# Attention layer on eight cores: half of the first stacks are picked by TensorE instead of the DMA queue, and TensorE adds the triangle to masked scores in the opening

## The chip, the cores and the metric

The kernel runs on the 8 cores of one Trainium2 chip. Two cores share one of 4 batch elements and take turns by tiles of 128 rows, so that each core computes 1024 of 2048 rows. The cores do not exchange data. The metric is the device time in microseconds of the slowest core.

## The reference

One pre-norm transformer layer in float32, x of 4 x 2048 x 256, 16 heads of 16:

```python
qkv = layernorm(x) @ W_attn + b_attn
scores = einsum('bhqd,bhkd->bhqk', q, k) * 0.25      # causal: later keys are -inf
x = x + softmax(scores) @ v (heads joined) @ W_proj + b_proj
h = layernorm(x) @ W_fc' + gate * (... v.T @ fast_b.T @ u.T)   # W_fc' ternary weights times a scale
x = x + (relu(h) ** 2) @ W_proj'                     # 256 -> 1024 -> 256
```

## The kernel before, in words

**Stage 1 (build_qkv).** Four chunks of 512 rows are normalised, transposed and multiplied by W_attn. Each product is kept as a high and a low part (`parts`, two fp32r tiles of 128 x 512, written by ScalarE at L951 and VectorE at L889), since one fp32r product is not exact enough. `parts` lies in the room that the probabilities (`probs`) take later.

**Stacks.** Attention works on stacks: in partitions 0 to 47 lie three terms of 16 rows of a head (high or low part, by `Q_PART` and `K_PART`), in partitions 64 to 111 those of a second head, with marks (mask rows) and the row maxima below each. So one matmul over 56 or 58 rows gives the exact product with the mask in it. `self.early` (ks01, qs01) holds the stacks of units 0 and 1 (a unit is 4 heads), `sh.later` (ks23, qs23) those of units 2 and 3. A stack is filled from `parts` by `load_stacks`: six DMAs of 128 KB per entry of `LOADS` (L701), 12 entries, all issued by SyncE on one queue. Entries 0 to 5 serve the first chunk of queries (`("q", 0)`, `("k", 0)`, `("k", 1)` for units (0, 1), then for units (2, 3)); 6 to 11 serve the second. The marks come from DRAM (`load_k_marks`, `load_q_marks`, L713 and L722).

**Stage 2 (build_attention).** A task is a unit and a chunk of 512 queries, 8 tasks. Before a task's exponentials its row maxima must be known. An item (`MAXES`) is one slot of two PSUM banks, filled by TensorE (`form_max`, L1393) and read by VectorE (`reduce_max`). Of five items of a diagonal block one is "plain" (one maximum over 1024 columns, L1198), three are "window" (a fused add of the triangle and maximum on each 512 columns, L1205, twice) and one is "mixed" (L1205 twice on 256 columns, L1209 once). There are two slots, so TensorE is at most two items ahead. When a task's items are done, its maxima are turned (`turn_max`, L1377), copied by ScalarE (`take_rows`, L1152) and stored into the q stack by two DMAs (`store_rows`, L1053).

The order of the whole stage is one list, `plan()`, which every engine walks. The first 28 items (`OPENING`) stand before any exponential: the opening. Items 0 to 19 are of units 0 and 1, items 20 to 27 of unit 2. In the opening TensorE has matmuls without use (`fill`, L347: `ITEM_FILLS` = 2 after each item, `ROW_FILLS` = 6 before each `turn_max`, `LAST_FILLS` = 16 at its end). Then come the scores (L1409), exponentials (L1142) and values (L1436), with the remaining items between them; `ps_s` is a ring of three banks, counted by `RING_USES`. The first scores of a task wait for its stored maxima (`rows_in`).

Where the change sits, stage 2 of SyncE reads:

```python
for load in LOADS[3:6]:
    load_stacks(sp, sh, load)
for what, x in PLAN:
    if what == "rows":
        store_rows(x)
        for load in AFTER_ROWS.get(x, []):   # {0: LOADS[8], LOADS[9]; 1: LOADS[10:12]}
            load_stacks(sp, sh, load)
```

and item 20 on TensorE waits for `stack_in` of those loads and for `late_marks`.

**Stage 3 (build_mlp)** is the feed-forward part. The change does not touch it.

## Time and profile before

| | us |
|---|---|
| median of 3 runs | 380.49 (379.78, 380.49, 403.85) |
| the profiled execution | 376.63 |
| its span, slowest core (core 3) | 374.9 |
| spans of cores 0 to 7 | 369.4, 371.3, 371.9, 374.9, 373.3, 363.9, 366.6, 374.6 |
| stage 1 on core 3 | 0 to about 51 |
| opening on core 3 (items 0 to 27) | 53.9 to 109.0 |
| scores and values | 109.0 to about 317 |
| feed-forward part | to 374.9 |

The span is from the first to the last instruction of a core; the execution's own time has 1.7 us around it. A timeline row gives start, length, engine, line and operation of one instruction or of several merged (x8). In brackets stands how long the engine sat idle before it and who released it.
### The profile page before, as it was taken

What the parts mean: (1) busy time and instruction counts of PE and PEld (TensorE: products, weight loads), DVE (VectorE), ACT (ScalarE), POOL (GpSimd) and SP (SyncE); (2) the same over time, 40 slices, a digit from 0 to 9 for tenths busy, and PEclk for the clock granted to TensorE, in tenths of its full rate; (3) what the DMA queues carried; (4) which work ended last, traced back from release to release, by engine and by line L of the source; (5) the groups of instructions that cost most, each with busy time, mean ns of one, the idle gap of its engine ahead of it and who ended that gap; (6) DMA issues with size and microseconds to landing.
All of it is one profiled execution on the core that took longest, in us unless ns stands there. A gap on an engine that the chain in (4) does not pass through costs nothing.

```text
span 374.9 us, 7102 instructions; the slowest of 8 cores (363.9 to 374.9 us)
## 1 busy us (share of the span) xinstructions
PE 335.5 (90%) x2761; PEld 196.7 (52%) x2761; DVE 286.5 (76%) x628; ACT 216.1 (58%) x396; POOL 60.3 (16%) x72
## 2 busy tenths in 40 slices
PE   7598989931999999999999999999999997959995
PEld 2487864520555544454345444444444455839884
DVE  4869849950667799999999999999497835465742
ACT  6663320000025688888888888888875755552570
POOL 5000000000001011210001001000146110272290
PEclk9799999985795799999999999999999999898999
DMA  7869999987292000010000000400174000130101
GB/s 176 194 89 122 135 136 137 104 138 139 53 136 37 1 32 3 31 32 4 30 3 3 31 1 4 123 32 3 23 195 153 0 2 3 49 93 3 56 0 58
DMA packets 19846, 24.00 MB, mean 64 GB/s; under 512 B 6216, under 2 KB 12200, under 8 KB 19652
## 3 DMA queue, kind: packets, MB, share of 16 engines
q1 hardware_dynamic: 19812, 23.54, 33.6%
q8 instruction: 22, 0.36, 0.4%
q14 instruction: 12, 0.10, 0.1%
HBM read 10.57 MB, written 3.33 MB: 37 GB/s over the span
## 4 chain that ended last, share of the span: by engine, by line
PE 62%; DVE 13%; DMA 12%; SPq 6%; ACT 3%; issue 2%; POOLq 1%; POOL 0%; DVEq 0%; ACTq 0%
PE ps_acc L1436 19%; PE ps_s L1409 15%; PE ps_m L1393 9%; DMA ks<-probs 6%; SPq L701 4%; PE ps_acc L347 3%; DMA r_in<-r_scr 2%; DMA w_qkv_in<-in_L_attn_W_attn 2%; PE ps_acc L1692 2%; DVE sums_masked L1205 2%; DVE maxes L1198 2%; DVE xn_t L580 1%; DVE probs L889 1%; PE ps_s L1692 1%; PE ps_m L1468 1%
## 5 line engine op out<-in xcount | busy, mean ns | idle before, releaser
L1142 ACT ACTIVATE probs<-ps_s 128x512 f32<-128x512 f32 x288 | 155.5, 596 | 52.2 <-PE ps_s L1409 48.6
L1198 DVE TENSOR_REDUCE maxes<-ps_m 128x2 f32<-128x1024 f32 x80 | 96.7, 1220 | 19.4 <-PE ps_m L1393 18.8
L1436 PE MATMUL ps_acc<-probs,vs 128*32 128x256 f32 (+1 forms) x1280 | 93.7, 376 | 2.3 <-ACT acc_sb L1165 1.9
L1393 PE MATMUL ps_m<-ks,qs 56*128 56x512 f32 (+3 forms) x416 | 67.7, 369 | 17.1 <-DMA ks<-probs 14.2
L1205 DVE CUSTOM_DVE_ANT_0 sums_masked<-ps_m,window 128x512 f32<-128x512 f32 (+1 forms) x128 | 73.2, 620 | 10.4 <-PE ps_m L1393 8.9
L1409 PE MATMUL ps_s<-qs,ks 58*128 58x512 f32 (+3 forms) x384 | 77.5, 422 | 0.0
L1409 PEld LDWEIGHTS ps_s<-qs,ks 58*128 58x128 f32 x384 | 36.5, 190 | 54.5 <-ACT probs L1142 47.6
L1113 POOL TENSOR_SCALAR_AFFINE_SELECT probs<-probs 128x512 f32<-128x512 f32 x32 | 20.9, 665 | 266.0 <-ACT probs L1142 266.0
L1393 PEld LDWEIGHTS ps_m<-ks,qs 56*128 56x128 f32 x416 | 38.7, 195 | 32.2 <-issue 18.4
L1436 PEld LDWEIGHTS ps_acc<-probs,vs 128*32 128x32 f32 x1280 | 27.0, 109 | 38.8 <-issue 24.5
L1152 ACT CAST max_rows<-ps_s 32x128 fp32r<-32x128 f32 x8 | 2.0, 247 | 50.0 <-PE ps_s L1377 49.9
L1595 POOL TENSOR_TENSOR hid<-square,hid 128x512 fp32r<-128x512 f32 x16 | 24.0, 1522 | 28.1 <-DVE square L1606 24.1
L347 PE MATMUL ps_acc<-w_o 128*128 128x512 f32 x82 | 28.2, 454 | 0.0
L1606 DVE TENSOR_TENSOR square<-relu 128x512 f32<-128x512 f32 x12 | 13.1, 1095 | 7.0 <-ACT relu L1665 6.5
L347 PEld LDWEIGHTS ps_acc<-w_o 128*128 128x128 f32 x82 | 14.2, 202 | 6.8 <-issue 3.5
L227 PE MATMUL ps_qk<-xn_t,w_qkv 128*128 128x512 f32 x24 | 10.9, 453 | 4.8 <-DVE xn_t L580 4.8
L1665 ACT ACTIVATE relu<-ps_s 128x512 f32<-128x512 f32 x16 | 9.5, 596 | 8.2 <-PE ps_s L229 6.7
L228 PE MATMUL ps_s<-mxn_t,w 128*128 128x512 f32 x32 | 12.6, 395 | 0.0
L227 PE MATMUL ps_s<-mxn_t,w 128*128 128x512 f32 x32 | 12.6, 395 | 0.0
L229 PE MATMUL ps_s<-mxn_t,w 128*128 128x512 f32 x32 | 12.6, 395 | 0.0
L951 ACT ACTIVATE probs<-ps_qk,b_qk 128x512 fp32r<-128x512 f32 x12 | 8.0, 684 | 8.0 <-PE ps_qk L229 8.0
L889 DVE SCALAR_TENSOR_TENSOR probs<-ps_qk,b_qk,probs 128x512 fp32r<-128x512 f32 x12 | 8.4, 746 | 4.3 <-ACT probs L951 4.3
(144 smaller groups left out, 393.1 us busy)
## 6 DMA issues: line engine op xcount, KB each, us to landing
ks<-probs SPq DMA_DIRECT2D x48, 128.0 KB, 13.4
qs<-probs SPq DMA_DIRECT2D x24, 128.0 KB, 10.4
x<-in_x SPq DMA_DIRECT2D x4, 512.0 KB, 8.1
o_scr<-acc_sb SPq DMA_DIRECT2D x8, 256.0 KB, 2.3
ks<-k_marks_scr SPq DMA_DIRECT2D x4, 320.0 KB
latent<-in_L_ffn_w_fc SPq DMA_DIRECT2D x1, 1024.0 KB, 6.3
mx<-in_x SPq DMA_DIRECT2D x2, 512.0 KB, 8.2
o_in<-o_scr SPq DMA_DIRECT2D x4, 256.0 KB
```

Source lines behind the costliest of these rows:

```text
L227: pe.matmul(out, sh, mh, start=start, stop=False)
L347: pe.matmul(bank, w_o[:, 0, 0, 0:P], w_o[:, 0].rearrange("p k d -> p (k d)"), start=True, stop=True, skip_group_check=True)
L701: sp.dma_start(dst.bitcast(F32), tile[r * P // 2:(r + 1) * P // 2, part].bitcast(F32)).then_inc(sh.stack_in[stack_of(load)], 16)
L1113: pool.affine_select(out=tile, in_=tile, compare_op=ALU.is_ge, fill=0.0, base=0, pattern=[[0, GH], [1, P]], channel_multiplier=-1).then_in ...
L1142: act.activation(probs[:, s % RING, bank], ps_s[:, use % BANKS], ACT.Exp).then_inc(ring_taken, 1)
L1198: last = dve.tensor_reduce(most[:, :, p, t, spot], ps_m[:, 2 * slot:2 * slot + 2], AX.X, ALU.max)
L1205: last = dve.tensor_tensor_reduce(sums_masked[:, use % SLOTS, r, 0:width], ps_m[:, 2 * slot + r, 0:width], window[:, windowed(t):windowed( ...
L1393: last = pe.matmul(ps_m[:, 2 * slot + r, col:col + width], stacks.q[c][rows, stacks.at(u, p), tt * P:(tt + 1) * P], stacks.k[rows, stacks. ...
L1409: last = pe.matmul(ps_s[:, place, col:col + width], stacks.k[rows, stacks.at(u, p), j * P:(j + 1) * P], stacks.q[c][rows, stacks.at(u, p), ...
L1436: last = pe.matmul(ps_acc[h * VW:(h + 1) * VW, q0 + a - col:q0 + b - col], vs[:, j, GH * u + h], probs[:, s % RING, h, a:b], start=(s in T ...
L1595: pool.tensor_tensor(hid[:, 1, m], square[:, m], hid[:, 0, m].bitcast(F32), ALU.subtract).then_inc(low_done, 1)
L1606: dve.tensor_tensor(square[:, m], relu[:, m], relu[:, m], ALU.mult).then_inc(dve_squared, 1)
```

## The change

1. `LOADS[3:6]` (the stacks of units 2 and 3 for the first chunk of queries, 18 DMAs) are no longer issued. `LOADS[8:12]` take their place in SyncE's queue, all 24 DMAs ahead of `store_rows(0)`.
2. Twelve events "turn" (three loads by `GH` = 4) are put behind items 0 to 11 in the plan. For each, TensorE multiplies `parts` (high, then low) by a 0/1 matrix `turner` into a bank of the `ps_s` ring, and ScalarE copies 2 x 48 partitions from it into the later stacks. Item 20 waits for the last of these copies in place of `stack_in`.
3. ScalarE builds `turner` in stage 1 behind the first chunk: seven instructions. It takes the place of `w_qkv_in`; a spacer keeps the room.
4. In the opening TensorE adds the triangle to each item that is not plain: two matmuls of 128 columns. VectorE takes one maximum over 1024 columns for every item.
5. Fills: two less one for a turn and less one for a triangle.
6. `Q_PART` goes from 0, 1, 0 to 1, 0, 0 (which term is the low part; same number of products).

```diff
-Q_PART = [0, 1, 0]
+Q_PART = [1, 0, 0]
...
+TURNS = (1 + SHARERS) * GH
+def masked_by_pe(y):
+    return y < OPENING and MAXES[y][1][0] != "plain"
...
-    got = [event for y in range(by[0]) for event in max_events(y)]
+    got = [event for y in range(by[0]) for event in max_events(y) + [("turn", y)] * (y < TURNS)]
...
-AFTER_ROWS = {0: [LOADS[8], LOADS[9]], 1: LOADS[10:12]}
+TURNED = [(load, y) for load in LOADS[3:6] for y in range(GH)]
...
+def turner_of(sh, what, part, y):
+    first = TURN_FROM[what, part]
+    return sh.turner[:, first:first + 2 * GH].rearrange("p g (d y) -> p y (g d)", y=GH)[:, y]
...
+            def build_turner():
+                act.wait_ge(weights_split, 1)
+                halves = [keep["ident"][:, r * ROW:(r + 1) * ROW].rearrange("p (o s) -> p o s", o=1) for r in range(2)]
+                act.activation(sh.turner[:, 0:TURNER_GROUPS], halves[0].to_broadcast([P, TURNER_GROUPS, ROW]), ACT.Copy,
+                               scale=0.0).then_inc(sh.turner_set, 1)
+                act.wait_ge(sh.turner_set, 1)
+                for (first, end), r in TURNER_ONES:
+                    act.copy(sh.turner[:, first:end], halves[r].to_broadcast([P, end - first, ROW]))
+                act.copy(sh.turner[:, IDENT_GROUP:TRIANGLE_GROUP], keep["ident"][:].rearrange("p (g s) -> p g s", s=ROW))
...
-            for load in LOADS[3:6]:
+            for load in LOADS[8:12]:
                 load_stacks(sp, sh, load)
...
                     store_rows(x)
-                    for load in AFTER_ROWS.get(x, []):
-                        load_stacks(sp, sh, load)
...
+            def take_turned(i):
+                (what, c, units), y = TURNED[i]
+                use = RING_USES["turn", i]
+                act.wait_ge(ring_filled, use + 1)
+                for r in range(2):
+                    rows = slice(ROW * r, ROW * r + TERMS)
+                    dst = sh.later.q[c][rows, y] if what == "q" else sh.later.k[rows, y, c * CH:(c + 1) * CH]
+                    last = act.copy(dst, ps_s[rows, use % BANKS])
+                last.then_inc(ring_taken, 1)
...
-                if kind == "plain":
+                if masked_by_pe(y) and kind == "mixed":
+                    spots = most[:].rearrange("q r p t i -> q r p (t i)")[:, :, p, 0:2 * SPOTS + 2:2 * SPOTS + 1]
+                    halves = ps_m[:, 2 * slot:2 * slot + 2].rearrange("q r (h s) -> q r h s", h=2)
+                    last = dve.tensor_reduce(spots, halves, AX.X, ALU.max)
+                elif kind == "plain" or masked_by_pe(y):
                     last = dve.tensor_reduce(most[:, :, p, t, spot], ps_m[:, 2 * slot:2 * slot + 2], AX.X, ALU.max)
...
+            def turn_part(i):
+                load, y = TURNED[i]
+                n, m = source_of(load)
+                bank = await_bank(RING_USES["turn", i])
...
+                for part in range(PARTS):
+                    last = pe.matmul(ps_s[:, bank], turner_of(sh, load[0], part, y), sh.parts[n][:, tiles_of(n).index(m), part],
+                                     start=(part == 0), stop=(part == PARTS - 1), skip_group_check=True)
+                last.then_inc(ring_filled, 1)
...
                 if y in MAX_START:
-                    pe.wait_ge(stack_in[stack_for(u, c)], 16 * STACK)
+                    if stack_for(u, c) in stack_in:
+                        pe.wait_ge(stack_in[stack_for(u, c)], 16 * STACK)
+                    else:
+                        pe.wait_ge(ring_taken, RING_USES["turn", TURNS - 1] + 1)
...
+                if masked_by_pe(y):
+                    t = pieces[0][1]
+                    for r in range(2):
+                        last = pe.matmul(ps_m[:, 2 * slot + r, t * P:(t + 1) * P],
+                                         sh.turner[:, IDENT_GROUP:TRIANGLE_GROUP].rearrange("p g s -> p (g s)"),
+                                         sh.turner[:, TRIANGLE_GROUP:TURNER_END].rearrange("p g s -> p (g s)"), start=False,
+                                         stop=True, skip_group_check=True)
...
-                        fill(pe, keep["w_o"], ps_acc[:], ITEM_FILLS if x + 1 < OPENING else LAST_FILLS)
+                        fill(pe, keep["w_o"], ps_acc[:], LAST_FILLS if x + 1 == OPENING else ITEM_FILLS - (x < TURNS) - masked_by_pe(x))
```

How the change moves instructions. TensorE, items 0 to 2, before (`ps_acc<-w_o` is a fill, ks01 and qs01 are the early stacks):

```order
L347 MATMUL ps_s<-w_o 128x512 x8
L1393 MATMUL ps_m<-ks01,qs01_0 128x512 x2
L347 MATMUL ps_acc<-w_o 128x512 x2
L1393 MATMUL ps_m<-ks01,qs01_0 128x512 x2
L347 MATMUL ps_acc<-w_o 128x512 x2
L1393 MATMUL ps_m<-ks01,qs01_0 128x256 x4
```

and the same place in the change:

```order
L355 MATMUL ps_s<-w_o 128x512 x8
L1479 MATMUL ps_m<-ks01,qs01_0 128x512 x2
L355 MATMUL ps_acc<-w_o 128x512
L1446 MATMUL ps_s<-parts,turner 128x512 x2
L1479 MATMUL ps_m<-ks01,qs01_0 128x512 x2
L1485 MATMUL ps_m<-turner 128x128 x2
L1446 MATMUL ps_s<-parts,turner 128x512 x2
L1479 MATMUL ps_m<-ks01,qs01_0 128x256 x4
```

A masked item of the first twelve has no fill any more; two matmuls on `turner` for the triangle and two for the turn stand in their place.

SyncE's queue from the later marks on, before:

```order
L713 DMA ks<-k_marks_scr 10x4x2048 x2
L722 DMA qs_0<-q_marks_scr 8x4x512 x2
L722 DMA qs_1<-q_marks_scr 8x4x512 x2
L701 DMA qs_0<-probs 16x4x512 x6
L701 DMA ks<-probs 16x4x512 x12
L1053 DMA qs_0<-max_rows 2x8x128 x2
L701 DMA ks<-probs 16x4x512 x6
L701 DMA qs_1<-probs 16x4x512 x6
```

and in the change:

```order
L742 DMA ks<-k_marks_scr 10x4x2048 x2
L751 DMA qs_0<-q_marks_scr 8x4x512 x2
L751 DMA qs_1<-q_marks_scr 8x4x512 x2
L730 DMA ks<-parts 16x4x512 x6
L730 DMA qs_1<-parts 16x4x512 x6
L730 DMA ks<-parts 16x4x512 x12
L1101 DMA qs_0<-max_rows 2x8x128 x8
```

The first stored maxima now stand behind 24 stack loads where they stood behind 18, and the two groups of loads behind stored maxima are gone.

## Rows read from the trace of the kernel before

**Rows 1.** The page: the span, and busy time with share of each engine.

```profile
span 374.9 us, 7102 instructions; the slowest of 8 cores (363.9 to 374.9 us)
...
PE 335.5 (90%) x2761; PEld 196.7 (52%) x2761; DVE 286.5 (76%) x628; ACT 216.1 (58%) x396; POOL 60.3 (16%) x72
```

**Rows 2.** Spans of the cores with their granted clock, core 7.

```profile
core 7: 374.6 us, clock 0.936
```

**Rows 3.** Timeline of core 3, TensorE, opening: start, length, operation, idle before.

```profile
53.88 0.50 PE L1393 MATMUL ps_m<-ks,qs 56*128 56x512 f32 x2 [1.32 <-DMA qs<-q_marks_scr]
54.31 0.73 PE L347 MATMUL ps_acc<-w_o 128*128 128x512 f32 x2
54.98 0.50 PE L1393 MATMUL ps_m<-ks,qs 56*128 56x512 f32 x2
...
92.77 0.79 PE L1393 MATMUL ps_m<-ks,qs 56*128 56x512 f32 x2 [14.15 <-DMA ks<-probs]
...
94.64 0.79 PE L1393 MATMUL ps_m<-ks,qs 56*128 56x512 f32 x2
...
105.09 3.93 PE L347 MATMUL ps_acc<-w_o 128*128 128x512 f32 x16
108.95 0.51 PE L1409 MATMUL ps_s<-qs,ks 58*128 58x512 f32 x2
```

**Rows 4.** Timeline of core 3, VectorE, first items of the opening.

```profile
54.53 1.23 DVE L1198 TENSOR_REDUCE maxes<-ps_m 128x2 f32<-128x1024 f32 x1 [3.04 <-PE ps_m L1393]
55.67 0.68 DVE L1205 CUSTOM_DVE_ANT_0 sums_masked<-ps_m,window 128x512 f32<-128x512 f32 x1
...
59.34 0.42 DVE L1205 CUSTOM_DVE_ANT_0 sums_masked<-ps_m,window 128x256 f32<-128x256 f32 x1
...
60.63 1.22 DVE L1198 TENSOR_REDUCE maxes<-ps_m 128x2 f32<-128x1024 f32 x1
```

**Rows 5.** Windows of core 3: busy us (instructions), clock, DMA share, GB/s.

```profile
60.00:70.00 10.00, 9.64 (x45) 5.17 (x46) 9.93 (x30) 0.00 (x0) 0.00 (x0) 1.00 1.01 125
...
82.00:86.00 4.00, 0.00 (x0) 0.00 (x0) 0.00 (x0) 0.00 (x0) 0.00 (x0) 0.50 0.98 158
...
110.00:114.00 4.00, 3.01 (x16) 1.35 (x13) 3.93 (x14) 3.22 (x8) 0.63 (x1) 0.82 1.06 123
...
122.00:126.00 4.00, 4.00 (x30) 1.94 (x30) 2.10 (x8) 2.17 (x4) 0.00 (x0) 0.50 0.00 0
```

**Rows 6.** Timeline of core 3, ScalarE, stage 1.

```profile
28.29 0.69 ACT L951 ACTIVATE probs<-ps_qk,b_qk 128x512 fp32r<-128x512 f32 x1 [0.29 <-PE ps_qk L229]
...
31.25 1.08 ACT L572 CAST xn_t<-ps_t 128x512 fp32r<-128x512 f32 x2 [0.91 <-PE ps_t L979]
...
41.36 1.06 ACT L572 CAST xn_t<-ps_t 128x512 fp32r<-128x512 f32 x2
```

**Rows 7.** Timeline of core 3, issues of SyncE's queue.

```profile
50.74 0.75 SPq L713 DMA_DIRECT2D ks<-k_marks_scr  x2
...
53.54 3.81 SPq L701 DMA_DIRECT2D qs<-probs  x6
...
71.91 2.50 SPq L1053 DMA_DIRECT2D qs<-max_rows  x2
```

**Rows 8.** L701 on core 3 in two windows: issue times; then least, median, greatest time to landing.

```profile
L701 SPq DMA_DIRECT2D qs<-probs x6: 559/594/644, 53.5 to 56.8; - x6
...
DMA to landing us min/median/max: 5.0/11.2/17.3
...
L701 SPq DMA_DIRECT2D ks<-probs x4: 580/916/1343, 76.6 to 79.5; - x4
...
DMA to landing us min/median/max: 14.0/15.8/16.4
```

**Rows 9.** Timeline of core 7, TensorE: the first item and the first scores.

```profile
54.46 0.50 PE L1393 MATMUL ps_m<-ks,qs 56*128 56x512 f32 x2
...
111.00 0.51 PE L1409 MATMUL ps_s<-qs,ks 58*128 58x512 f32 x2
```

More of the change, by code:

```diff
@@ L202, in plan @@
     return got
-RING_USES = {event: i for i, event in enumerate(event for event in plan() if event[0] in ("bank", "rows"))}
+RING_USES = {event: i for i, event in enumerate(event for event in plan() if event[0] in ("bank", "rows", "turn"))}
 def banks_taken(s):
@@ L606, in __init__ @@
         self.early = Stacks(t, [0, 1], "left")
+        with ExitStack() as room:
+            self.w_qkv_in = Tensors(nc, room, sems).sb("w_qkv_in", [P, KD, 3 * DIM], side="right")
+        self.turner = t.sb("turner", [P, KD * 3 * DIM // ROW, ROW], F32R, side="right")
+        self.turner_set = t.sem("turner_set")
+        with ExitStack() as room:
+            all_parts = Tensors(nc, room, sems).sb("parts", [P, RING * GH * CH], F32R)
         self.probs = t.sb("probs", [P, RING, GH, CH])
@@ L685, with source_of @@
 STACK = (1 + SHARERS) * len(PLACES)
+def source_of(load):
+    what, c, units = load
+    n, m = (SHARERS * c, 0) if what == "q" else (c, KD)
+    return n, m + units[0] // 2
+def turner_of(sh, what, part, y):
+    first = TURN_FROM[what, part]
+    return sh.turner[:, first:first + 2 * GH].rearrange("p g (d y) -> p y (g d)", y=GH)[:, y]
 def load_stacks(sp, sh, load):
@@ L920, in set_values @@
                                 ones[:].rearrange("p (o e) -> p o e", o=1).to_broadcast([P, (end - first) * HEADS, VW]))
+            def build_turner():
[7 more added lines that the diff above has]
+                act.copy(sh.turner[:, IDENT_GROUP:TRIANGLE_GROUP], keep["ident"][:].rearrange("p (g s) -> p g s", s=ROW))
+                act.wait_ge(sh.window_set, 1)
+                last = act.copy(sh.turner[:, TRIANGLE_GROUP:TURNER_END],
+                                keep["window"][:, (TT - 1) * P:TT * P].rearrange("p (g s) -> p g s", s=ROW))
+                last.then_inc(sh.turner_set, 1)
             act.wait_ge(ones_set, 1)
@@ L956, in body @@
                     norm.take_root(act, n + 2)
+                if n == 0:
+                    build_turner()
             over_chunks(act, body)
@@ L1169, in scalar @@
                     exponentials(*x)
+                elif what == "turn":
+                    take_turned(x)
                 elif what == "rows":
```

24 lines of the change are left out of this document (17 added, 7 removed).

## The prediction

> **What bounds the kernel now.** I read the page first: TensorE is busy for 335.5 of 374.9 us, no other engine is near [rows 1]. So a change pays where TensorE stands still or runs at the lower clock. The waits and TensorE's timeline name the place. At 53.88 the opening starts; the item at 92.77 (item 20, the first on the later stacks) follows 14.15 us of idle time, released by the DMA of the stacks [rows 3]. This wait comes once and is the largest of TensorE. It costs more than its length: the windows show clock 1.00 in the opening before it, 0.50 inside it [rows 5], and an item after it takes 1.87 us (92.77 to 94.64) where 1.10 us did before (53.88 to 54.98) [rows 3]. VectorE is the pace inside the opening: 9.93 busy of 10 us from 60 to 70, beside TensorE's 9.64 of 10 us with fills [rows 5]. The first scores start at 108.95 [rows 3]. From there on the plan is the same in both kernels, so I take the whole gain or loss as the move of this point. A second dip of the clock comes 4 us after the first scores: 0.82 from 110 to 114, where TensorE is busy 3.01 of 4 us, and still 0.50 from 122 to 126 [rows 5]. The same instructions stand there after the change, so I leave it in.
>
> **The change, part by part.** All sums are for core 3.
>
> *The wait at item 20.* The 18 loads it waited for are gone. What it waits for now is (a) ScalarE's last turned copy, (b) the late marks. For (a): item 11's turn is over at about 70, see below, and item 20 comes near 80. For (b): the marks are issued from 50.74 to 53.5, ahead of the loads issued from 53.54 to 56.8 [rows 7, 8], of which none landed later than 17.3 us after its issue, so by 74.1 [rows 8]. The marks' own landing stands in no row. If the queue keeps its order they are in at least 6 us early. I cost this wait at nothing; its cover is that order.
>
> *Items 0 to 11.* An item's own matmuls take 0.43 us (53.88 to 54.31) and two fills with the switches around them 0.67 us (54.31 to 54.98) [rows 3]. A turn is two matmuls of 128 x 512 like two fills: 0.67. Its weights are read with a stride, which no row shows; bounds are 0.67 and twice that. The triangle is two matmuls of 128 columns: 256 columns at the rate of the item (0.43 for 1024) make 0.11, and at the price of one item's whole set 0.43; I take 0.2, nearer to the lower end since columns are what is paid. Of the twelve, nine are masked: 0.43 + 0.2 + 0.67 = 1.30 us. Three are plain with one fill (half of 0.67): 1.43. Together 9 x 1.30 + 3 x 1.43 = 16.0 us. ScalarE's two copies of a turn are like the two casts of 512 columns in 1.06 us [rows 6], under 1.30, and the ring of three banks gives it slack. VectorE takes one maximum each, 1.14 (54.53 to 55.67) [rows 4], also under 1.30. So TensorE is the pace here: item 12 starts at 53.9 + 16.0 = 69.9.
>
> *Items 12 to 27.* TensorE needs 0.43 + 0.2 + one fill 0.33 = 0.96 us for a masked item and 1.10 for a plain one, VectorE 1.14 for each. Before, VectorE paid 1.22 for a window item (six fused halves from 55.67 to 59.34, 0.61 each) and 1.29 for a mixed one (59.34 to 60.63) [rows 4]: 0.08 and 0.15 saved. VectorE is the pace: 15 x 1.14 = 17.1 us from item 12 to item 27. The two `turn_max` places have six extra fills each (16 take 3.86 us from 105.09 to 108.95 [rows 3], so six take 1.45) and a transpose; the second slot covers about a third of it: 1.2 us each, 2.4 together.
>
> *End of the opening.* Item 27's own matmuls 0.6 us and 16 fills 3.9 us: 69.9 + 17.1 + 2.4 + 0.6 + 3.9 = 93.9. Against 108.95 that is 15.0 us earlier. The parts: the 14.15 us wait, about 2.5 us of low clock behind it (three items at 0.77 more), some 2 us less VectorE work, less about 2 to 4 us that the turns cost.
>
> *The first scores' own wait.* `store_rows(0)` is queued behind all 24 loads now. Before, SyncE issued it at 71.91 behind 18 loads [rows 7], and six more loads had gone out by 79.5 + 0.6; the last four of these landed 14.0 to 16.4 us after issue, up to 95.9 [rows 8]. The same six are now ahead of the stored maxima, issued 2.5 us earlier, so the maxima go out at about 78. A transfer as small as this may land soon or behind its predecessors: bounds 84 and 96. With 93.9 on the other side the wait is 0 to 2.1 us; I take 0.6. The same queue carries `store_rows(1)` behind them, due only with the second task.
>
> The Trainium skill ("DMA: Bandwidth & Descriptors", section "Queues, rings and completion order") says that on each DMA engine descriptors are consumed in ring order, while a DMA that is split over fewer engines may complete before an earlier wide one. By ring order alone the first scores would start at 96 and the time be 1.5 us above my number; the spread of landings in rows 8 (5.0 to 17.3 us in one group) fits engines that are unequally far.
>
> *ScalarE in stage 1.* `turner` is 1856 columns in seven instructions; at 0.53 us per 512 columns [rows 6] that is 1.9 us, some 2.3 with the wait between. It comes before 28.29 and pushes that activation to about 30.2; the idle 0.29, more between, and 0.91 before 31.25 [rows 6] take it up but for 0.2 us. That lands on the chain only if VectorE's next use is due at once; I take 0. Without that cover it would be at most 2.3.
>
> *Sum.* First scores on core 3 at 94.5 in place of 108.95: 14.4 us less, span 360.5. Core 7 starts its opening 0.6 us later and has its first scores at 111.00 [rows 9], span 374.6 [rows 2]; the same 40.6 us from its first item at 54.46 give 95.1, and by the late end of the queue's bound 97.5, so 358.7 to 361.1. Cores 3 and 7 are the slowest two; I take 361.0 for the slowest core, 13.9 us less than 374.9. The profiled execution took 376.6 and would take 362.7. The median of the runs shown is 380.5, 3.9 us (1%) above it; I give the number against the median: 380.5 - 13.9 = **366.6**. Two per cent of it, 7.6 us, is about what a measurement of this kernel can tell from no change.
>
> **The rivals.**
>
> *A. The turned items are dearer.* Strided weights at twice the price add 0.67 x 12 = 8 us, copies of 1.5 us per item on ScalarE add 2.4. For it: no row shows either. Against: the weight load runs beside the matmul before it. Gain 6 to 12 us, time 368.5 to 374.5.
>
> *B. The queue decides the first scores.* If the 24 loads ahead of the stored maxima keep the slowest engines 2 to 4 us beyond the 95.9 of rows 8, the scores start at 98 to 100. That takes 3.5 to 5.5 us off the gain: time 370 to 372. Against: six loads fewer are in the queue by then, at about 1 us of issue each.
>
> *C. Slower: the clock falls in the opening.* Of the 54 fills between the items 33 are gone, and TensorE waits for a bank of the ring at each turn. The row 110 to 114 shows what such waits do: busy 3.01 of 4 us, clock 0.82, then 0.50 for over 10 us though it is busy all the time [rows 5]. At the lower clock (an item with its fills 1.87 against 1.10 us) the twelve turned items take 2.15 us, the others 1.65, the fills at the end 6.9: 53.9 + 25.8 + 26.4 + 5.6 + 7.5 = 119.2, 10 us later than now: 391. It turns into a loss from about 17 of 28 items at 1.2 GHz, and is over 2% only if nearly all are. Against it: TensorE has no slack in items 0 to 11, and 0.96 busy of 1.14 us after.
>
> The Trainium skill ("TensorE: Matmul & The Clock Gate", section "A second HAM failure mode: psum-queue depth-cycling") describes this: cycling through PSUM banks with short idle times between groups makes the clock swing. By that rule the time would be C's.
>
> *D. Nothing moves.* Item 20 waits for the late marks in place of the loads, since their landing was hidden behind 92.77. If they land with the slowest loads of that time, only VectorE's 2 us are won less the turns: 378 to 381. Against: they were issued first.
>
> *E. The second dip goes too.* With no DMA beside the first scores the dip might not come: about 13 us at half clock (113 to 126) hold 13 x (1 - 1.10/1.87) = 5.4 us by the two item times of rows 3. Time 361.
>
> **How the numbers follow.** Forecast (364 to 369) 0.60; A 0.15; B 0.10; E 0.06; D 0.05; C 0.04. The time is that of the forecast, 366.6. Range 361 to 373: it takes in E at its lower end, B, and most of A; it leaves out C, D and A's last part, under 0.15. Faster by over 2% is below 372.9: forecast, B, E and most of A, 0.88. Within 2%: D and the rest of A, 0.08. Slower: C, 0.04.
>
> **What would show it.** TensorE's idle time before item 20 under 1 us; clock 1.00 from 54 to 94; turned items 1.3 us apart, later ones 1.14; first scores on core 3 at 93.5 to 96, and the wait there released by the DMA of stored maxima or by nothing; spans of the cores closer together than 11 us, since their spread came with the landing of the loads; the dip behind the first scores still there. It is wrong if item 20 has a new wait of over 3 us (D), if the turned items are over 1.6 us apart (A), if the first scores wait over 3 us (B), or if the clock is 0.50 anywhere in the opening (C).

## The result, and the profile after

The changed kernel took **365.98 us** (median of four executions: 361.96, 365.96, 365.99, 379.46); the kernel before took 380.13 on the same chip. The ratio is 0.960, with a 95% interval of 0.950 to 0.970. The execution at 379.46 is left out of that ratio: one core took 377.7 in it while the seven others took 356.8 to 367.0. The experiments below look for the cause. The predicted time was 366.6 with a range of 361 to 373.

The page of the changed kernel, to be held against [rows 1]: span, busy time with share of each engine, and (section 5) the group of VectorE's maxima over 1024 columns (count, busy, mean ns, idle before).

```profile
span 364.2 us, 7096 instructions; the slowest of 8 cores (354.4 to 364.2 us)
...
PE 338.3 (93%) x2796; PEld 202.5 (56%) x2796; DVE 285.7 (78%) x557; ACT 232.1 (64%) x427; POOL 61.7 (17%) x72
...
L1264 DVE TENSOR_REDUCE maxes<-ps_m 128x2 f32<-128x1024 f32 x97 | 117.2, 1220 | 11.5 <-PE ps_m L1479 7.0
```

TensorE's busy time hardly moved (335.5 to 338.3 us). What went is its standing still. VectorE has 71 instructions fewer (628 to 557), with the same busy time.

The timeline of TensorE on core 2, the slowest, answers to [rows 3]. L1479 is an item's own matmuls, L1485 the triangle, L1446 the turn, L355 a fill, L1502 the scores:

```profile
53.87 0.50 PE L1479 MATMUL ps_m<-ks,qs 56*128 56x512 f32 x2 [1.09 <-DMA qs<-q_marks_scr]
...
54.64 0.63 PE L1446 MATMUL ps_s<-parts,turner 128*128 128x512 f32 x2
55.20 0.50 PE L1479 MATMUL ps_m<-ks,qs 56*128 56x512 f32 x2
55.63 0.44 PE L1485 MATMUL ps_m<-turner 128*128 128x128 f32 x2
55.91 0.81 PE L1446 MATMUL ps_s<-parts,turner 128*128 128x512 f32 x2
56.65 0.50 PE L1479 MATMUL ps_m<-ks,qs 56*128 56x256 f32 x4
...
71.07 0.50 PE L1479 MATMUL ps_m<-ks,qs 56*128 56x256 f32 x4
...
77.03 0.50 PE L1479 MATMUL ps_m<-ks,qs 56*128 56x512 f32 x2
...
78.16 0.51 PE L1479 MATMUL ps_m<-ks,qs 56*128 56x256 f32 x4
...
81.61 0.50 PE L1479 MATMUL ps_m<-ks,qs 56*128 56x512 f32 x2
...
91.65 3.86 PE L355 MATMUL ps_acc<-w_o 128*128 128x512 f32 x16
95.44 0.51 PE L1502 MATMUL ps_s<-qs,ks 58*128 58x512 f32 x2
...
97.59 0.50 PE L1479 MATMUL ps_m<-ks,qs 56*128 56x512 f32 x2 [0.41 <-DVE maxes L1271]
...
98.89 0.50 PE L1479 MATMUL ps_m<-ks,qs 56*128 56x512 f32 x2 [0.55 <-DVE maxes L1275]
```

Item 20 starts at 81.61 with no idle time before it, and no other core has any there. A turned masked item takes 55.20 to 56.65, 1.45 us; item 12 starts at 71.07, 17.2 us after the first; a later masked item takes 77.03 to 78.16, 1.13 us. The first scores start at 95.44, 41.57 us after the first item, with no wait. On all eight cores that distance is 41.5 to 41.6 us. On core 3, for which the prediction was worked out, they start at 93.68, against 108.95 in [rows 3].

Behind the first scores the dip of the clock is still there, with the DMA engines at rest now (share 0.00 to 0.02). Windows of core 2 (columns as in [rows 5]):

```profile
94.00:98.00 4.00, 3.59 (x25) 2.41 (x23) 1.77 (x7) 1.96 (x4) 0.00 (x0) 1.00 0.00 0
98.00:102.00 4.00, 2.56 (x19) 1.27 (x17) 3.93 (x12) 3.26 (x8) 0.63 (x1) 0.97 0.02 6
102.00:106.00 4.00, 4.00 (x30) 1.94 (x30) 3.07 (x13) 1.45 (x3) 0.50 (x1) 0.50 0.01 4
...
118.00:122.00 4.00, 4.00 (x33) 1.69 (x33) 2.57 (x6) 2.61 (x6) 0.64 (x1) 0.50 0.00 0
```

Its length differs between the cores of one execution: the time at 0.50 is 6.8 us on core 7 (span 354.4), 10.2 on cores 0, 3 and 4 (356.9 to 359.7), 17.1 on core 6 (361.5), 20.5 on cores 1, 2 and 5 (359.9 to 364.2). The spread of the spans is 9.8 us, hardly under the 11 us of before. From the first scores to the end of the span the cores took 263.0 to 266.0 us before the change and take 261.7 (core 7) to 268.8 us (core 2) now.

### The profile page after: what moved, and what is told of

Same layout as the page of the kernel before. It is cut to its first block, busy times and chain, and to the rows that moved or that the text cites. A ratio compares the mean times of both kernels' runs of the same rounds, so it can differ in the third digit from the quotient of the medians.

```text
span 364.2 us, 7096 instructions; the slowest of 8 cores (354.4 to 364.2 us)
## 1 busy us (share of the span) xinstructions
PE 338.3 (93%) x2796; PEld 202.5 (56%) x2796; DVE 285.7 (78%) x557; ACT 232.1 (64%) x427; POOL 61.7 (17%) x72
## 4 chain that ended last, share of the span: by engine, by line
PE 70%; DVE 13%; DMA 9%; ACT 4%; issue 1%; SPq 1%; POOLq 1%; POOL 0%; DVEq 0%; ACTq 0%
PE ps_acc L1529 21%; PE ps_s L1502 16%; PE ps_m L1479 12%; DMA qs<-q_marks_scr 4%; PE ps_acc L355 4%; PE ps_m L1485 2%; PE ps_acc L1787 2%; DMA r_in<-r_scr 2%; PE ps_s L1446 2%; DMA x<-in_x 2%; DVE stats_attn L470 1%; DVE sums_masked L1271 1%; PE ps_s L1787 1%; PE ps_m L1561 1%; PE ps_m L1558 1%
## 5 line engine op out<-in xcount | busy, mean ns | idle before, releaser
L1264 DVE TENSOR_REDUCE maxes<-ps_m 128x2 f32<-128x1024 f32 x97 | 117.2, 1220 | 11.5 <-PE ps_m L1479 7.0
L1529 PE MATMUL ps_acc<-probs,vs 128*32 128x256 f32 (+1 forms) x1280 | 95.4, 382 | 2.3 <-ACT acc_sb L1224 1.9
L1502 PE MATMUL ps_s<-qs,ks 58*128 58x512 f32 (+3 forms) x384 | 78.0, 425 | 0.0
L1479 PE MATMUL ps_m<-ks,qs 56*128 56x512 f32 (+3 forms) x416 | 67.2, 368 | 3.1 <-DMA qs<-q_marks_scr 1.1
L1502 PEld LDWEIGHTS ps_s<-qs,ks 58*128 58x128 f32 x384 | 36.6, 192 | 55.3 <-ACT probs L1189 47.6
L1271 DVE CUSTOM_DVE_ANT_0 sums_masked<-ps_m,window 128x512 f32<-128x512 f32 (+1 forms) x84 | 48.4, 617 | 8.3 <-PE ps_m L1479 6.8
L1479 PEld LDWEIGHTS ps_m<-ks,qs 56*128 56x128 f32 x416 | 39.0, 197 | 14.0 <-issue 4.1
L355 PE MATMUL ps_acc<-w_o 128*128 128x512 f32 x49 | 15.7, 419 | 0.0
L997 ACT ACTIVATE parts<-ps_qk,b_qk 128x512 fp32r<-128x512 f32 x12 | 7.9, 684 | 6.5 <-PE ps_qk L236 6.5
L918 DVE SCALAR_TENSOR_TENSOR parts<-ps_qk,b_qk,parts 128x512 fp32r<-128x512 f32 x12 | 8.3, 744 | 4.0 <-ACT parts L997 4.0
L1200 ACT CAST ks<-ps_s 48x512 fp32r<-48x512 f32 x16 | 9.3, 580 | 2.3 <-PE ps_s L1446 2.2
```

The costliest lines, as they stand in the source:

```text
L355: pe.matmul(bank, w_o[:, 0, 0, 0:P], w_o[:, 0].rearrange("p k d -> p (k d)"), start=True, stop=True, skip_group_check=True)
L1264: last = dve.tensor_reduce(most[:, :, p, t, spot], ps_m[:, 2 * slot:2 * slot + 2], AX.X, ALU.max)
L1271: last = dve.tensor_tensor_reduce(sums_masked[:, use % SLOTS, r, 0:width], ps_m[:, 2 * slot + r, 0:width], window[:, windowed(t):windowed( ...
L1479: last = pe.matmul(ps_m[:, 2 * slot + r, col:col + width], stacks.q[c][rows, stacks.at(u, p), tt * P:(tt + 1) * P], stacks.k[rows, stacks. ...
L1502: last = pe.matmul(ps_s[:, place, col:col + width], stacks.k[rows, stacks.at(u, p), j * P:(j + 1) * P], stacks.q[c][rows, stacks.at(u, p), ...
L1529: last = pe.matmul(ps_acc[h * VW:(h + 1) * VW, q0 + a - col:q0 + b - col], vs[:, j, GH * u + h], probs[:, s % RING, h, a:b], start=(s in T ...
```

## The experiments

Each kernel is the changed one with the edit shown. They ran on four chips, each with the kernel before beside them, whose median was 378.3 us (13 executions) beside the two halves, the loads behind the stored maxima and the fills at the scores; 380.5 (7) beside the late marks, the contiguous turner and the two kernels with turns ahead; 379.5 (12) beside no fills between items and 14 fills; 381.2 (11) beside the last two. So kernels of different groups are compared by their ratios to it where there is one; their medians can differ by the chip.

### Each half of the change by itself

```diff
 def masked_by_pe(y):
-    return y < OPENING and MAXES[y][1][0] != "plain"
+    return False
```

> The change with its second half undone: no triangle matmuls, VectorE masks every window and mixed item again; turns, queue order and number of fills as in the change. Theory (the turns carry the whole gain): in items 0 to 11 TensorE needs 0.28 us less per masked item (0.43 + 0.74 = 1.17 us, under VectorE's 1.22 to 1.29), so they come 1.24 us apart in place of 1.44, 2.3 us won; items 12 to 27 come 1.22 to 1.29 apart in place of 1.13, about 1.6 us lost. First scores 40.5 to 41.5 us after the first item (41.6 in the change), time 362 to 367, ratio to the kernel before 0.95 to 0.965. Rival (the triangle in TensorE carries part of the gain): first scores 43.5 us or more after the first item, time 368 or more.

Measured: 368.14 us (364.68 to 376.25), ratio 0.968 [0.961, 0.975]. The other half, with `TURNS = 0` and SyncE's queue as before:

```diff
-TURNS = (1 + SHARERS) * GH
+TURNS = 0
...
-            for load in LOADS[8:12]:
+            for load in LOADS[3:6]:
```

> The change with its first half undone: the stacks of units 2 and 3 come by 18 DMAs again, in the order of the kernel before; TensorE adds the triangle in the opening. Theory: the wait at item 20 is back and longer, since items 0 to 19 end about 2 us earlier and the loads land when they did: 15 to 17 us idle on the slowest cores, the clock at 0.50 behind it, first scores within 1.5 us of before, time 377 to 381, ratio 0.99 to 1.00. Rival (VectorE's saving moves the end by itself): time 375 or less.

Measured: 382.82 us (378.08 to 386.01), ratio 1.011 [1.006, 1.016]. The ratio's interval leaves out 1, so it is a small loss, where 377 to 381 was expected. Item 20 of that kernel on core 0, TensorE:

```profile
96.97 0.80 PE L1482 MATMUL ps_m<-ks,qs 56*128 56x512 f32 x2 [18.37 <-DMA ks<-parts]
```

The turns carry the gain: without them the wait is back. The triangle brings TensorE to item 20 only 0.6 us sooner (24.1 us after item 0 on cores 0 and 3, against 24.7 on cores 3 and 7 of the kernel before), and not the 2 us that were expected. The wait is longer by more than that. Item 20 starts at 88.0 to 97.0 us in this trace and at 83.5 to 93.8 in the one before, so the loads landed later; why they did stays open. Behind the wait, where the clock is at 0.50 at first, the way from item 20 to the first scores takes 16.9 to 22.8 us for 16.2 to 17.2 before.

Beside the turns the triangle may be worth 2 to 3 us (368.14 against 365.98 by the medians, 0.968 against 0.960 by the ratios), but the intervals overlap, and this is not shown. What is shown is where it acts. Without it VectorE is the pace of the masked items again and TensorE waits for it. TensorE and windows of core 1, turns only:

```profile
75.96 0.50 PE L1479 MATMUL ps_m<-ks,qs 56*128 56x256 f32 x4 [0.20 <-DVE maxes L1264]
77.18 0.51 PE L1479 MATMUL ps_m<-ks,qs 56*128 56x384 f32 x4 [0.28 <-DVE maxes L1271]
```

```profile
76.00:80.00 4.00, 3.44 (x19) 1.91 (x19) 4.00 (x15) 0.00 (x0) 0.00 (x0) 0.85 0.87 144
80.00:84.00 4.00, 4.00 (x12) 1.83 (x11) 3.82 (x12) 0.00 (x0) 0.00 (x0) 0.50 0.65 136
```

Waits of 0.20 to 0.28 us per item, and the clock is at 0.50 in the window behind them. All eight cores fall there, between 75.5 and 79.9 us: five for 6.8 us, two for 10.2 and core 1 for 20.5. The first scores come 41.3 to 41.4 us after the first item on five cores, no later than in the changed kernel, 42.4 on two and 46.5 on core 1. So the forecast holds for the opening of most cores (40.5 to 41.5 us), and misses the time (362 to 367 us).

### SyncE's queue: where the loads and the marks stand

```diff
-            for load in LOADS[8:12]:
-                load_stacks(sp, sh, load)
...
                     store_rows(x)
+                    for load in AFTER_ROWS.get(x, []):
+                        load_stacks(sp, sh, load)
```

> The change, but the 24 loads of the second query chunk stand behind the first and second stored maxima, 12 each, as in the kernel before. Theory (their place in the queue costs and gives nothing): first scores 41.6 us after the first item as in the change, no wait for stored maxima in either; the second 12 loads now run beside the first scores. Span as the change, 354 to 364 us, within the spread of the low-clock stretch. Rival (the loads' traffic beside the first scores prolongs that stretch or delays the step that needs them): a new wait for a DMA over 1 us behind the first scores, or first scores over 1 us later.

Measured in one execution: seven cores at 354.4 to 362.6, core 5 at 379.3, so 381.04 in all. On the seven, first scores come 41.5 to 41.6 us after the first item, as in the changed kernel: the stored maxima's place behind the loads costs nothing there. What core 5 did is read below. Next, the late marks behind the loads instead of ahead of them:

```diff
-            load_k_marks(...)   # and load_q_marks: the later stacks' marks
             for load in LOADS[8:12]:
                 load_stacks(sp, sh, load)
+            load_k_marks(...)   # and load_q_marks
```

> The change, but the six DMAs of the later marks stand behind the 24 late stack loads in the queue in place of ahead of them. Theory (item 20's only other input from the queue was covered by its place ahead of the loads): TensorE now waits at item 20, near 80 to 82 us, until about 92 to 96 us, released by a DMA of marks; 11 to 15 us idle, the clock at 0.50 behind it, first scores 16 to 20 us later than the change, spans 372 to 382. Rival (the marks land on engines with no backlog): no wait or under 3 us, spans as the change.

Measured: 382.39 us in one execution, all cores 376.8 to 380.7. The waits of TensorE on core 7 (total us, times, longest):

```profile
PE ps_m L1479 <- DMA qs<-q_marks_scr: 14.4, 1, 14.4
```

On the eight cores this wait is 10.9 to 17.3 us. It is rival D, made to happen: a wait as long as the old one comes back when the marks (for the queries four DMAs of 64 KB) are queued behind the 24 loads of 128 KB. The prediction's cover for this wait, the place of the marks in the queue, is real, and without it the turns gain nothing.

### What the stride of the turner costs

`turner_of` reads every fourth column. With adjacent ones:

```diff
-    return sh.turner[:, first:first + 2 * GH].rearrange("p g (d y) -> p y (g d)", y=GH)[:, y]
+    return sh.turner[:, first + y:first + y + 2].rearrange("p g s -> p (g s)")
```

> The change with the 128 weight columns of a turn read side by side in place of every fourth column; it picks other rows, so the later stacks do not hold what the reference needs, and only its time is read. Theory (the turn pair at 0.74 us, against 0.67 for a pair of fills, pays for the switch between work over 56 and 128 rows, not for the stride): turned masked items stay 1.43 to 1.45 us apart. Rival (strided weights are dearer): they come 1.36 us apart or less.

Measured: 366.48 us in one execution; this kernel picks other rows, so only its times mean something. TensorE on core 4, a turned item and the first scores:

```profile
54.99 0.63 PE L1446 MATMUL ps_s<-parts,turner 128*128 128x512 f32 x2
55.54 0.50 PE L1479 MATMUL ps_m<-ks,qs 56*128 56x512 f32 x2
...
56.25 0.68 PE L1446 MATMUL ps_s<-parts,turner 128*128 128x512 f32 x2
56.86 0.50 PE L1479 MATMUL ps_m<-ks,qs 56*128 56x256 f32 x4
...
90.86 3.86 PE L355 MATMUL ps_acc<-w_o 128*128 128x512 f32 x16
98.03 0.50 PE L1502 MATMUL ps_s<-qs,ks 58*128 58x512 f32 x2 [3.31 <-DMA qs<-max_rows]
```

The turn takes 0.61 us (56.25 to 56.86) where it took 0.74 (55.91 to 56.65), and the item 1.32 for 1.45. So the stride costs 0.13 us in a turn that stands behind a triangle. In a plain item the turn stands behind a fill, and there it costs nothing: 0.55 us (54.99 to 55.54) and 0.56 (54.64 to 55.20 in the changed kernel). Nine of the twelve turns are behind a triangle, 1.2 us in all, and core 2, which waits for nothing, has its first scores 40.43 us after the first item for 41.57. Core 4 does not get this: it is ready at 94.7 and waits 3.31 us for the stored maxima; six other cores wait 0.45 to 2.09. That is the mechanism of rival B, which the changed kernel just misses.

### The dip behind the first scores

```diff
                     if x < OPENING:
                         fill(pe, keep["w_o"], ps_acc[:], LAST_FILLS if x + 1 == OPENING else ITEM_FILLS - (x < TURNS) - masked_by_pe(x))
+                    elif x < OPENING + 5:
+                        fill(pe, keep["w_o"], ps_acc[:], 2)
```

> The change with two extra fills behind each of items 28 to 32, the items between the first scores, where TensorE waited 0.4 to 0.55 us for VectorE per item and was busy 2.6 to 3.0 of 4 us before the clock fell. Theory (these waits make the clock fall, and the length of the stretch at 0.50, 7 to 21 us by core in the change, sets which core is last): with them filled the clock stays at 1.00, spans of all cores 351 to 358 us, time 355 to 361, ratio 0.935 to 0.95, at a cost of under 1.5 us for the fills. Rival 1 (the fall comes from the kind of work, matmuls over 56 and 58 rows, not from the waits): the stretch at 0.50 is still there on all cores, time 364 to 368. Rival 2 (it is only put off): it starts some us later, behind item 33, and lasts as long.

Measured: 358.16, 359.53, 378.88 and 379.92 us. Ratio without the last two 0.947 [0.942, 0.951], against 0.960 of the change. Windows of core 0, from the first scores on:

```profile
94.00:98.00 4.00, 4.00 (x22) 1.90 (x20) 3.93 (x14) 2.38 (x6) 0.64 (x1) 1.00 0.01 4
98.00:102.00 4.00, 4.00 (x40) 2.72 (x43) 3.80 (x13) 3.15 (x7) 0.00 (x0) 1.00 0.02 6
```

The same work, with fills in the waits of 0.41 and 0.55 us that the changed kernel has there: TensorE is busy 4.00 of 4 us, the dip is gone on all cores, and the spans of the profiled execution lie within 5.1 us (352.7 to 357.8). So the waits are its cause: the matmuls over 56 and 58 rows are still there and do not make it by themselves, and it is not put off to a later place. But two of the four executions had a core or two at 377 to 378, so the expected 355 to 361 us came in half of them.

### The core that runs the opening at 1.2 GHz

The trace with the late loads behind the maxima has such a core. Core 5, TensorE, then its windows:

```profile
53.87 0.50 PE L1480 MATMUL ps_m<-ks,qs 56*128 56x512 f32 x2 [1.71 <-DMA qs<-q_marks_scr]
...
81.70 3.29 PE L355 MATMUL ps_acc<-w_o 128*128 128x512 f32 x7
...
103.66 3.29 PE L355 MATMUL ps_acc<-w_o 128*128 128x512 f32 x7
106.75 0.41 PE L1457 MATMUL ps_s<-ident,max_parts 128*32 128x128 f32 x1
...
116.11 0.51 PE L1503 MATMUL ps_s<-qs,ks 58*128 58x512 f32 x2
```

```profile
54.00:56.00 2.00, 2.00 (x10) 1.27 (x10) 1.23 (x1) 0.68 (x2) 0.00 (x0) 0.97 0.78 109
56.00:60.00 4.00, 4.00 (x15) 2.36 (x14) 2.45 (x2) 2.22 (x4) 0.00 (x0) 0.50 0.67 107
...
100.00:104.00 4.00, 4.00 (x14) 2.33 (x13) 2.53 (x6) 0.00 (x0) 0.00 (x0) 0.50 0.02 3
```

TensorE stands still for 1.71 us ahead of item 0; from 56 on the clock is 0.50, with TensorE busy all the time, for 51 us. First scores come 62.2 us after the first item in place of 41.5. It is what rival C describes, on one core. Two first tries to cure it moved three turns into the wait ahead of item 0 (and halved the fills there), the other nine behind items 0 to 8, or behind every second item, where masked items without a turn lose their fill too. Both keep the two fills at the scores. The heart of the edits:

```diff
+AHEAD = 3
+TURN_ITEMS = [0, 1, 2, 3, 4, 5, 6, 7, 8]      # spread: [0, 2, 4, 6, 8, 10, 12, 14, 16]
-WARM_FILLS, FIRST_FILLS, ITEM_FILLS, LAST_FILLS = 18, 8, 2, 16
+WARM_FILLS, FIRST_FILLS, ITEM_FILLS, LAST_FILLS = 18, 4, 2, 16
```

> The change with three further edits: the first three turns stand ahead of TensorE's wait for the early marks (fills there 4 in place of 8), the other nine behind items 0 to 8, and two extra fills behind each of items 28 to 32. Theory (where one core ended at 378 to 379 us, its clock had fallen at the opening's first microseconds, behind an idle wait of 1.7 us for the early marks, and stayed at 0.50): with turns in that wait TensorE idles less, the fall comes in fewer runs or none; first scores 40.5 to 41 us after the first item, all cores 351 to 357 us, every run 355 to 361. Rival (the fall has nothing to do with that wait): some runs are at 376 to 380 as before.

> As the kernel with three turns ahead, but the nine others stand behind every second item from 0 to 16, and masked items without a turn have no fill there. Theory (in the change items 0 to 11 are paced by TensorE at 1.44 us, since turn, triangle and item come together; spread, the sum over two items, 1.44 + 0.71, is under VectorE's 2.28): items 0 to 17 come 1.14 us apart on average, first scores 38 to 38.5 us after the first item, time 2 to 3 us below the kernel with turns ahead. Rival (TensorE's idle time of 0.1 us per pair, as with the triangle undone, lets the clock fall in the opening): windows at 0.50 between 56 and 92 us, first scores 41 us or more after the first item.

Measured: medians of 368.63 (360.68 to 372.46, five executions) and 370.82 (365.45 to 375.22, six). Most cores end at 352 to 357, as early as in any kernel here, but nearly every execution had one to four cores at 363 to 374. So neither met its forecast of the times; with the turns spread, the first scores come 39.4 us after the first item on the four cores that neither fell nor waited (38 to 38.5 expected). On others the stored maxima are late again: 2.17 us on core 3 of the first, with the clock at 1.00 behind it; 2.06 and 3.29 us on cores 3 and 6 of the second, where the clock is then at 0.50 for 13.7 and 10.2 us. With the turns spread, core 2 has the same picture: 1.26 us of standing still, then 0.50 from 57 to 81 us, until just behind a group of fills at 77.64. A failure as versions, they give the second example.

The next two ask what pulls the clock down. One takes the fills between items away, the other puts 14 fills ahead of the wait for the early marks (and has those at the scores):

```diff
-                        fill(pe, keep["w_o"], ps_acc[:], LAST_FILLS if x + 1 == OPENING else ITEM_FILLS - (x < TURNS) - masked_by_pe(x))
+                        fill(pe, keep["w_o"], ps_acc[:], LAST_FILLS if x + 1 == OPENING else 0)
```

> The change without any fill between the items of the opening (the 8 ahead, 6 at each turn of maxima and 16 at its end stay; 21 fewer). Theory (case C of the prediction): it is waits of TensorE for VectorE that pull the clock down. Items 12 to 27 then leave TensorE 0.3 to 0.5 us of each 1.14 us idle, so the clock goes to 0.50 within the opening on most cores, items 12 to 27 run at 1.4 to 1.65 us, the first scores come 45 to 50 us after the first item in place of 41.6, and the time is 369 to 376. Rival: the fills are of no use once turns and triangles stand there: clock 1.00, items still 1.14 apart by VectorE, plain turned items 0.3 us shorter, first scores 40.5 us after the first item, and 365 us or a little less.

Measured: 371.67 us (370.11 to 371.80), ratio 0.978 [0.973, 0.984], first scores 46.1 to 47.5 us after the first item. Core 3, TensorE and windows:

```profile
73.75 0.50 PE L1479 MATMUL ps_m<-ks,qs 56*128 56x512 f32 x2 [0.41 <-DVE maxes L1264]
74.88 0.78 PE L1479 MATMUL ps_m<-ks,qs 56*128 56x512 f32 x2 [0.63 <-DVE maxes L1262]
```

```profile
68.00:72.00 4.00, 4.00 (x24) 2.74 (x22) 3.18 (x6) 2.46 (x5) 0.00 (x0) 1.00 1.03 150
72.00:76.00 4.00, 2.96 (x18) 1.86 (x16) 3.49 (x3) 0.00 (x0) 0.00 (x0) 0.87 1.08 160
76.00:80.00 4.00, 4.00 (x21) 2.93 (x20) 3.41 (x3) 0.00 (x0) 0.00 (x0) 0.50 0.73 127
```

All eight cores fall there; seven fall three times before 130, core 6 twice. Here the waits come from items 12 on, where TensorE has 0.4 to 0.6 us of slack per item. In the turned part before them the clock stays at 1.00. The 21 fills left between items are worth 5.7 us by the medians, 7 by the ratios.

```diff
-WARM_FILLS, FIRST_FILLS, ITEM_FILLS, LAST_FILLS = 18, 8, 2, 16
+WARM_FILLS, FIRST_FILLS, ITEM_FILLS, LAST_FILLS = 18, 14, 2, 16
```

> The change, with two fills behind each of items 28 to 32 (as before in the run that removed the second dip), and 14 in place of 8 fills ahead of the wait for the early marks. In four of the last kernels' executions one core or two ran the whole opening at 1.2 GHz and stood at 377 to 380 us, the others at 353 to 359; the one such core whose trace we have had stood still for 1.71 us ahead of its first item, other cores for 0.15 to 1.09 us. Theory: that standstill is what lets the clock fall there. Six more fills (1.4 us) cover it; they cost up to 1.2 us on cores that hardly waited. Expected by it: no core at a low clock in the opening in any of the runs, all of them at 358 to 361, ratio to before 0.947 to 0.952 with the median of all runs beside the fast one. Rival: the fall has another cause (turns and triangles in place of fills, or the chip's state): then about one run in three stands at 376 to 380 again, and the others at 358 to 361.

Measured: 362.79 us (359.75 to 378.79, six executions), ratio 0.952 [0.947, 0.958], with one at 371.63 and one at 378.79, so the expected end of such executions did not come. The profiled one has a fallen core, and it had stood still in spite of the fills. Core 1, TensorE:

```profile
49.77 3.38 PE L355 MATMUL ps_s<-w_o 128*128 128x512 f32 x14
54.95 0.51 PE L1479 MATMUL ps_m<-ks,qs 56*128 56x512 f32 x2 [1.80 <-DMA qs<-q_marks_scr]
...
83.03 3.29 PE L355 MATMUL ps_acc<-w_o 128*128 128x512 f32 x7
...
86.47 0.79 PE L1479 MATMUL ps_m<-ks,qs 56*128 56x384 f32 x4
87.19 0.48 PE L1485 MATMUL ps_m<-turner 128*128 128x128 f32 x2
```

The three fallen cores have two things in common: a standstill of 1.26 to 1.80 us ahead of item 0, and a clock that came back within 1.2 us of the end of a group of six or seven fills in a row. Such a group does not always lift it: core 5 above has one of seven fills at 81.70 too, and its clock stays at 0.50 for 22 us more, as does the clock of core 1 with the turns only through seven fills at 83.75. The last two kernels test one each (both with the fills at the scores): eight fills behind item 2, and 22 fills ahead of the wait.

```diff
# the group early
-... else ITEM_FILLS - (x < TURNS) - masked_by_pe(x))
+... else ITEM_FILLS - (x < TURNS) - masked_by_pe(x) + 8 * (x == 2))
# the wait covered
-WARM_FILLS, FIRST_FILLS, ITEM_FILLS, LAST_FILLS = 18, 8, 2, 16
+WARM_FILLS, FIRST_FILLS, ITEM_FILLS, LAST_FILLS = 18, 22, 2, 16
```

> The change, with two fills behind each of items 28 to 32, and a group of eight fills behind item 2. In the three traces where a core's clock fell at the first items (after 1.26, 1.71 and 1.80 us of standing still ahead of item 0), it stayed at 0.50 although TensorE was busy all the time, until a group of six or seven fills of 128x512 stood in a row (77.64 to 80.51, 83.03 to 86.32, 103.66 to 106.75), and was 1.00 right behind it. Theory: such a group lifts the clock wherever it stands. Put behind item 2 it costs every core 8 x 0.22 = 1.8 us, and a core that fell gets 1.00 back at about 62 in place of 83 to 107, so it loses 4 us and not 12 to 21. Expected by it: no run over 367, most at 360 to 363. Rival: the clock comes back at its own time, the groups only stood there: then one run in three is at 372 to 380, the others at 360 to 363.

> The change, with two fills behind each of items 28 to 32, and 22 in place of 8 fills ahead of the wait for the early marks. With 14 the one fallen core of the trace had ended them at 53.15 and still stood still until 54.95; eight more take 1.8 us and reach that point. On cores that did not wait all 14 added fills are paid, 3.1 us. Theory (the standstill ahead of item 0 lets the clock fall): no core at a low clock in the opening in any run, no idle over 0.3 us ahead of item 0, all runs at 359 to 363. Rival (another cause): again one run in three at 372 to 380, with a fallen core that had not stood still.

Measured: 363.75 us (359.96 to 364.79), ratio 0.956 [0.950, 0.961], for the group; **361.18 us (360.44 to 362.63)**, ratio 0.950 [0.945, 0.956], for the covered wait, six executions each. None of the twelve is above 364.8. In the second no core stands still ahead of item 0. Core 7, TensorE:

```profile
51.76 5.19 PE L355 MATMUL ps_s<-w_o 128*128 128x512 f32 x22
56.88 0.51 PE L1479 MATMUL ps_m<-ks,qs 56*128 56x512 f32 x2
```

Of 12 traces of kernels with turns (96 cores), five cores stood still for more than 1.2 us ahead of item 0 (1.26, 1.42, 1.71, 1.80, 2.20) and three of these fell at the first items; of the other 91 none did. Two cores of kernels without turns stood still as long (1.32 before, 2.29 with the triangle only) and did not fall. So the standstill goes with the fall, and it is not enough for it; what decides stays open.

The two last runs agree with this cause but do not prove it. With the wait covered no core takes over 360.9 us in six executions. With the wait left open and the early group none takes over 363.1 either, on the same chip. Whether the group lifted the clock of some cores, or no core fell there at all, these times cannot tell: the one trace with the group has no core that fell at the first items, and its slowest core (363.1 us) has 17.1 us at 0.50 from 261 us on, far behind the opening. Against the group as a cure stand the seven fills at 81.70 that lifted nothing.

The covered wait is the steadiest of the faster versions. Its greatest time is 2.2 us above its least. It is 4 to 5 us below the changed kernel (0.950 against 0.960), and that part comes with the fills at the scores, which have it without the cover too (0.947 in their two undisturbed executions).

## Why the prediction was right, and where not

**The wait at item 20.** Right: 0 us of idle time, from 14.15. The marks' place was its cover, shown by moving them: 14.4 us come back on core 7. Of the parts named under the sum, "some 2 us less VectorE work" was too much for items 0 to 19: the triangle alone brings 0.6 us there. The sum itself does not use it.

**Items 0 to 11.** The term was mis-sized: 17.2 us for 16.0. A masked item takes 1.45 us (the two mixed ones 1.55), not 1.30. The triangle takes 0.28 (55.63 to 55.91) where I took 0.2, between bounds of 0.11 and 0.43, and the turn 0.74 for 0.67. The part that no row showed, the stride, is 0.13 us of it, and only behind a triangle; contiguous columns give 0.61. Rival A's price, twice 0.67, is excluded. The plain turned item takes 1.33 (53.87 to 55.20) for 1.43.

**Items 12 to 27 and the end.** 71.07 to 91.65 is 20.6 us, where the terms 17.1 + 2.4 + 0.6 make 20.1, and 3.8 us of fills for 3.9. VectorE is the pace there, at 1.13 us for 1.14. The term that was small is the two turns of maxima: items 12 and 13 start 2.58 us apart (71.07 and 73.65), which is 1.45 above the pace and not 1.2, and the second place takes as long.

**The stored maxima.** The wait of 0.6 us did not come. Their stores were issued at 77.4 on core 2, for 78 predicted. But the bound of 96 for their landing was too low: with contiguous columns, where they are issued at 79.2, core 4 has them at 98.0. That the changed kernel waits for nothing is thus narrow. The Trainium skill ("DMA: Bandwidth & Descriptors", section "Queues, rings and completion order") has descriptors consumed in ring order on each engine; the waits of 2.17 and 3.31 us when TensorE comes earlier agree.

Together the first scores come 41.57 us after the first item, for 40.6 predicted: 1.2 more for the turned items, 0.5 for the later ones, 0.1 and 0.6 less for fills and wait.

**Stage 1.** The turner takes ScalarE 2.33 us (27.53 to 29.86) for 2.3 estimated, and delays nothing that shows, as taken. ScalarE on core 3, against [rows 6]:

```profile
27.53 1.20 ACT L955 ACTIVATE turner<-ident 128x1216 fp32r<-128x1216 f32 x1
...
29.86 1.25 ACT L997 ACTIVATE parts<-ps_qk,b_qk 128x512 fp32r<-128x512 f32 x2
31.01 1.06 ACT L580 CAST xn_t<-ps_t 128x512 fp32r<-128x512 f32 x2
```

The cast at 31.01 was at 31.25 before.

**Spans closer together.** Wrong in its reason. The step said that their spread came with the landing of the loads. That was so before: the first scores started 10.5 us apart (100.48 to 111.00) in spans 11 us apart. The loads are gone, the opening is equally long on all cores, and the spread is still 9.8 us. Core 2 ended at 364.2, core 7, taken at 358.7 to 361.1, at 354.4. Of these 9.8 us 2.7 are the start of the opening (53.87 and 51.18); the other 7.1 stand behind the first scores, where core 2 has 20.5 us at 0.50 and core 7 6.8. This second dip I had carried over as the same everywhere; before it was, with 10.2 to 13.7 us on all cores. With it fails the step "I take the whole gain or loss as the move of this point". Against the slowest core's predicted 361.0 that is 3.2 us, and the profiled execution took 365.96 where the sum gave 362.7. The predicted 366.6 meets the measured median of 365.98 by luck in part: 3.9 us had been added to go from the profiled execution to the median, and here the two are the same.

**Rival C.** Its chance of 0.04 and its size were both off, since it was thought of as one thing for all cores. The cause that I gave, waits within the items, exists: without fills all eight cores fall, and the median is 5.7 us longer. What the changed kernel meets is probably another: the standstill ahead of item 0. It was there before ([rows 3], 1.32 us) with the clock at 1.00 behind it; one of four executions of the change has a core at 377.7 us, which in that execution takes back the whole gain. That this core fell for the same reason is inferred from the traces of the variants, as that execution has no trace. The kernel before has executions with one late core too (core 0 at 386.2 in one of 387.98 us, the others at 369.1 to 380.0), so such a core is not wholly new. The Trainium skill ("TensorE: Matmul & The Clock Gate", section "A second HAM failure mode: psum-queue depth-cycling") has short idle times between groups make the clock swing; the kernel without fills between items does just that (1.00 to 0.50 three times on seven cores), at 371.7 us and not C's 391.

**Rival E** did not happen, and its reason is refuted: the DMA engines were at rest beside the first scores (share 0.00 to 0.02 on core 2, where [rows 5] have 1.06), and the dip came all the same. What removes the dip is filling TensorE's waits. The price was good: 5.4 us estimated, and the two fills behind each item at the scores bring the ratio from 0.960 to 0.947, about 5 us.

## What to carry to other kernels

Transfers that are waited for first belong ahead of the others in their queue: 14.4 us hung here on that order. When a long wait is removed, read the short ones that remain as clock risks as well as time: waits of 0.2 to 0.6 us per item, item after item, cost far more than themselves, and a single one of 1.3 to 1.8 us can. Fills placed in the waits between the first scores gave about 5 us; with the wait ahead of item 0 filled too, the times were steady in six executions. A saving on an engine ahead of an unmoved wait (the triangle alone) gives nothing.

## What the runs showed of the hardware

- A core whose clock fell at the start of dense work stayed at 0.50 for 24 to 51 us (three cores) with TensorE busy 4.00 of 4 us. The same work at the same busy share ran at 1.00 on the cores that had not fallen.
- Cores that execute the same instructions keep the lower clock for different times behind the same waits: 6.8 to 20.5 us in one execution. Two 128 x 512 fills in each of these waits kept it at 1.00 on all eight.
- Weights read at a stride of four columns cost 0.13 us more for two matmuls of 128 x 512 that follow two matmuls of 128 columns (0.74 for 0.61 us), and nothing where they follow a matmul of 512 columns (0.56 and 0.55 us).
- A turn's two copies of 48 x 512 on ScalarE take 1.17 us (55.31 to 56.48 on core 2), no less than two casts on 128 partitions (1.06 us, [rows 6]).
